# A linear layer with summed quantized adapters: 8 KB pieces, and the weights as the moving operand

**Trace summary.** How to read it: one execution, slowest core, us unless ns; L and a number is a source line. 1 busy time by engine, 2 the same in 40 slices (tenths; PEclk the granted TensorE clock), 3 DMA queues, 4 the chain that set the end, 5 groups by cost and what they waited for, 6 DMA issues and landing times.

```text
span 400.4 us, 2456 instructions
## 1 busy us (share of the span) xinstructions
PE 286.5 (72%) x848; PEld 149.2 (37%) x848; DVE 328.3 (82%) x311; ACT 66.2 (17%) x98; POOL 0.7 (0%) x6
## 2 busy tenths in 40 slices
PE   0053163799819991999369954998299909999994
PEld 0053163544414440544134422444244404444442
DVE  0466864999999999999999999999989999899600
ACT  1031231401201111111111211012101201111012
POOL 0000000000000000000000000000000000000000
PEclk9995865899957997799869995999599967999998
DMA  5999999999999999999999999999999999999974
GB/s 189 392 419 409 419 419 408 410 408 410 408 410 409 409 409 410 408 409 409 410 409 409 409 410 409 410 409 410 409 407 410 409 394 366 327 387 322 412 286 159
DMA packets 45454, 155.54 MB, mean 388 GB/s; under 512 B 2913, under 2 KB 4961, under 8 KB 44930
## 3 DMA queue, kind: packets, MB, share of 16 engines
q1 hardware_dynamic: 43952, 151.04, 96.1%
q10 hardware_dynamic: 1490, 4.35, 3.0%
HBM read 146.99 MB, written 8.39 MB: 388 GB/s over the span
## 4 chain that ended last, share of the span: by engine, by line
DMA 65%; DVE 16%; PE 16%; issue 1%; SPq 1%; ACT 0%; DVEq 0%
DMA ring<-_itok_Bx4096x_dram 65%; PE acc L257 14%; DVE W L212 8%; DVE odd L212 6%; DVE W L221 1%; PE acc L265 1%; PE turn L248 1%; SPq L140 0%; ACT WT L321 0%; ACT yT L327 0%; DVE W L198 0%; ACT xy L332 0%; SPq L147 0%; SPq L146 0%; DVE odd L208 0%
## 5 line engine op out<-in xcount | busy, mean ns | idle before, releaser
L257 PE MATMUL acc<-xT,WT 128*128 128x512 f32 x512 | 235.5, 616 | 1.2 <-ACT WT L321 1.2
L212 DVE SCALAR_TENSOR_TENSOR W<-ring,coef,W 128x1024 f32<-128x1024 int32 (+1 forms) x144 | 167.6, 1164 | 40.2 <-DMA ring<-_itok_Bx4096x_dram 33.5
L212 DVE SCALAR_TENSOR_TENSOR odd<-ring,coef,odd 128x1024 f32<-128x1024 int32 (+1 forms) x135 | 156.5, 1160 | 0.0
L257 PEld LDWEIGHTS acc<-xT,WT 128*128 128x128 f32 x512 | 99.4, 199 | 120.0 <-issue 116.4
L233 PE MATMUL turn<-ident,xy 128*128 128x128 f32 x128 | 23.2, 362 | 49.5 <-DMA xy<-in_x_dram 49.0
L327 ACT ACTIVATE yT<-acc,b_col 128x512 f32<-128x512 f32 x32 | 22.0, 687 | 196.5 <-PE acc L257 196.5
L248 PE MATMUL turn<-ident,W 128*128 128x128 f32 x64 | 14.1, 389 | 55.1 <-DVE W L221 54.8
L233 PEld LDWEIGHTS turn<-ident,xy 128*128 128x128 f32 x128 | 21.8, 195 | 50.6 <-DMA xy<-in_x_dram 28.7
L248 PEld LDWEIGHTS turn<-ident,W 128*128 128x128 f32 x64 | 11.2, 203 | 57.1 <-DVE W L221 56.2
L312 ACT COPY xT<-turn 128x1024 f32<-128x1024 f32 x16 | 15.8, 1014 | 50.7 <-PE turn L233 50.7
L321 ACT ACTIVATE WT<-turn,zp_sum 128x512 f32<-128x512 f32 x16 | 10.9, 688 | 70.0 <-PE turn L248 70.0
(11 more groups left out here) (11 smaller groups left out, 1.6 us busy)
## 6 DMA issues: line engine op xcount, KB each, us to landing
ring<-_itok_Bx4096x_dram SPq DMA_DIRECT2D x128, 1024.0 KB, 13.3
xy<-in_x_dram SPq DMA_DIRECT2D x4, 2048.0 KB, 22.5
out_dram<-xy SPq DMA_DIRECT2D x1, 6144.0 KB, 27.9
W<-in_L_cond_weight_dram ACTq DMA_DIRECT2D x8, 512.0 KB, 7.3
out_dram<-xy SPq DMA_DIRECT2D x4, 512.0 KB, 3.3
yT<-in_itok_Bx_dram ACTq DMA_DIRECT2D x1, 128.0 KB
scale_all<-in_condB_scale_dram SPq DMA_DIRECT2D x1, 16.0 KB, 4.9
zp_all<-in__lenS_dram ACTq DMA_DIRECT2D x1, 16.0 KB, 7.1
```

Of the source, the lines that this page charges most:

```text
L212: nc.vector.scalar_tensor_tensor(out=add_to, in0=ints, scalar=coef[:, i:i + 1], in1=add_to, op0=ALU.mult, op1=ALU.add).then_inc(summed, 1)
L257: mm = nc.tensor.matmul(acc[:, q, :], WT[:, b % 2, k, :], xT[:, k, q * BANK:(q + 1) * BANK], start=(k == 0), stop=(k == KT - 1))
```

**Starting point.**

| what | value |
|---|---|
| time, median of 3 runs | 402.73 us (402.66 to 402.92) |
| profiled execution: time, span | 402.41 us, 400.4 us |
| granted TensorE clock, mean | 0.869 |
| TensorE busy | 286.5 us (72%) |
| VectorE busy | 328.3 us (82%) |
| ScalarE busy | 66.2 us (17%) |
| moved by DMA | 155.54 MB, mean 388 GB/s |
| packets: all, those under 8 KB | 45454, 44930 |
| chain that ended last | DMA 65%, VectorE 16%, TensorE 16% |

**Computes.**

```python
dW = einsum('i,ijk->jk', scale * wscale, wq) + dot(scale, zp)      # wq: 32 x 1024 x 1024
W = weight + dW
b = bias + einsum('i,ij->j', scale * bscale, bq) + dot(scale, zp)
out = x + einsum('bsi,oi->bso', x, W) + b
```

**Modification.** Blocks 0 to 6 load each adapter's block with two neighbouring output rows on one partition, so that a piece is 8 KB; one adapter fills 64 partitions, and a tile holds two adapters, one on the lower and one on the upper 64. The last block has the same layout, with pieces of 2 KB as before. VectorE works on 2 x 1024 columns at once (2 x 512 in the last block) and keeps one sum instead of two, so that each operation waits for the one before it. The coefficients differ between the lower and upper 64 partitions. TensorE adds the two halves while it turns: it multiplies the sums by a 0/1 matrix named merge, once for each of the two rows, into the PSUM area where the plain weight (turned by a multiplication with the identity) and the identity already lie. In the product, xT is now stationary and 128 columns of WT move, so that tokens lie on the partitions; the bias is put into each bank first, by a product with 8 rows, and the turning back and ScalarE's bias step are gone. The transfers of x are issued after tiles 1, 4, 7 and 10 instead of 1, 5, 9 and 13.

```diff
+    whole = [(0, IN, j, 1) for j in range(N // PAIR)]
+    in_parts = [(k0, kc, j, 2) for k0, kc in HALVES for j in range(0, N // PAIR, 2)]
     tiles = [(b, *t) for b in range(NB) for t in (whole if b < MAIN else in_parts)]
...
+                b, k0, kc, j0, nj = tiles[j]
                 if j >= RING:
                     sp.wait_ge(summed, consumed[j - RING])
-                sp.dma_start(tile_view(j), wq[i0:i0 + ni, b * P:(b + 1) * P, k0:k0 + kc].rearrange("i p k -> p i k")
-                             ).then_inc(tile_loaded[j % RING], 16)
+                for n in range(nj):
+                    i0 = (j0 + n) * PAIR
+                    rows = wq[i0:i0 + PAIR, b * P:(b + 1) * P, k0:k0 + kc]
+                    sp.dma_start(tile_view(j)[:, n, :, :], rows.rearrange("a (r g) k -> a r g k", g=ROWS)
+                                 ).then_inc(tile_loaded[j % RING], 16)
...
-            x_every = 4
             for j in range(len(tiles)):
                 load_tile(j)
-                n, left = divmod(j, x_every)
+                n, left = divmod(j, X_EVERY)
...
+            nc.gpsimd.memset(merge[:, :, :], 0.0).then_inc(merge_filled, 1)
+            for g in range(ROWS):
+                for a in range(PAIR):
+                    pool.wait_ge(merge_filled, 1 + g * PAIR + a)
+                    nc.gpsimd.affine_select(out=merge[:, g, :], in_=merge[:, g, :], compare_op=ALU.not_equal,
+                                            fill=1.0, base=g - a * P, pattern=[[-1, P]], channel_multiplier=ROWS
+                                            ).then_inc(merge_filled, 1)
...
+            for j, (b, k0, kc, j0, nj) in enumerate(tiles):
+                total = sums[:, b % 2, :, k0:k0 + kc]
+                if j0 == 0 and k0 == 0 and b >= 2:
+                    dve.wait_ge(w_turned, (b - 1) * 2)
+                dve.wait_ge(tile_loaded[j % RING], 16 * sum(t[4] for t in tiles[j % RING:j + 1:RING]))
+                for n in range(j0, j0 + nj):
+                    ints = tile_view(j)[:, n - j0, :, :]
+                    if n == 0:
+                        nc.vector.tensor_scalar(total, ints, coef[:, n:n + 1], None, ALU.mult).then_inc(summed, 1)
                     else:
-                        add_to = odd[:, 0:kc] if i % 2 else part
+                        dve.wait_ge(summed, step)
                         nc.vector.scalar_tensor_tensor(
-                            out=add_to, in0=ints, scalar=coef[:, i:i + 1], in1=add_to,
+                            out=total, in0=ints, scalar=coef[:, n:n + 1], in1=total,
                             op0=ALU.mult, op1=ALU.add).then_inc(summed, 1)
                     step += 1
...
-                    nc.vector.tensor_tensor(part, part, odd[:, 0:kc], ALU.add).then_inc(summed, 1)
...
+            def turn_weight(b):
+                pe.wait_ge(weight_loaded, 16 * (b + 1))
+                if b >= 2:
+                    pe.wait_ge(WT_ready, (b - 1) * 2)
+                for k in range(KT):
+
+                    mm = nc.tensor.matmul(turn[:, b % 2, k * P:(k + 1) * P], w_rows[:, k * P:(k + 1) * P],
+                                          ident[:, :], start=(k % QT == 0), stop=False, skip_group_check=True)
+                nc.tensor.matmul(turn[:, b % 2, b * P:(b + 1) * P], ident[:, :], ident[:, :],
+                                 start=False, stop=False, skip_group_check=True)
+                mm.then_inc(weight_turned, 1)
+
+            def turn_sums(b, k0, kc):
 
                 pe.wait_ge(summed, min(n for (of, end), n in w_done.items() if of == b and end >= k0 + kc))
                 for k in range(k0 // P, (k0 + kc) // P):
-                    mm = nc.tensor.transpose(turn[:, b % 2, k * P:(k + 1) * P],
-                                             W[:, b % 2, k * P:(k + 1) * P], ident[:, :])
+                    for g in range(ROWS):
+                        mm = nc.tensor.matmul(turn[:, b % 2, k * P:(k + 1) * P], sums[:, b % 2, g, k * P:(k + 1) * P],
+                                              merge[:, g, :], start=False, stop=(g == ROWS - 1),
+                                              skip_group_check=True)
                 mm.then_inc(w_turned, 1)
+
+            def begin_bank(b, q):
+                if b:
+                    pe.wait_ge(y_ready, (b - 1) * Q + q + 1)
+                nc.tensor.matmul(as_tokens(q), ident[0:NB, b:b + 1].to_broadcast([NB, P]),
+                                 b_blocks[:, :].rearrange("n (t o) -> n t o", t=1).to_broadcast([NB, QT, P]),
+                                 start=True, stop=False, skip_group_check=True)
...
             def multiply(b, q, n, k0, kc):
                 pe.wait_ge(WT_ready, b * 2 + n + 1)
-                if k0 == 0 and b:
-                    pe.wait_ge(y_ready, (b - 1) * Q + q + 1)
-                for k in range(k0 // P, (k0 + kc) // P):
-                    mm = nc.tensor.matmul(acc[:, q, :], WT[:, b % 2, k, :], xT[:, k, q * BANK:(q + 1) * BANK],
-                                          start=(k == 0), stop=(k == KT - 1))
+                for t in range(QT):
+                    tok = (q * QT + t) * P
+                    for k in range(k0 // P, (k0 + kc) // P):
+                        mm = nc.tensor.matmul(acc[:, q, t * P:(t + 1) * P], xT[:, k, tok:tok + P], WT[:, b % 2, k, :],
+                                              start=False, stop=(k == KT - 1), skip_group_check=True)
                 if k0 + kc == IN:
                     mm.then_inc(bank_done, 1)
 
-            def turn_back(b, q):
-                pe.wait_ge(yT_ready, b * Q + q + 1)
-                for t in range(QT):
-                    mm = nc.tensor.transpose(acc[:, q, t * P:(t + 1) * P], yT[:, q % 2, t * P:(t + 1) * P],
-                                             ident[:, :])
-                mm.then_inc(y_turned, 1)
-
             for b in range(MAIN):
+                turn_weight(b)
+                for q in range(Q):
+                    begin_bank(b, q)
                 for part in HALVES:
-                    turn_weights(b, *part)
+                    turn_sums(b, *part)
+                if b == MAIN - 1:
+                    turn_weight(MAIN)
                 for q in range(Q):
                     if b == MAIN - 1 and q == Q - 1:
-                        turn_weights(MAIN, *LAST_PARTS[0])
+                        turn_sums(MAIN, *HALVES[0])
                     for n, part in enumerate(HALVES):
                         multiply(b, q, n, *part)
-                    if q:
-                        turn_back(b, q - 1)
-                if b < MAIN - 1:
-                    turn_back(b, Q - 1)
-
-            multiply(MAIN, 0, 0, *LAST_PARTS[0])
-            turn_back(MAIN - 1, Q - 1)
-            for q in range(1, Q):
-                multiply(MAIN, q, 0, *LAST_PARTS[0])
-            turn_weights(MAIN, *LAST_PARTS[1])
-            for q in range(Q):
-                multiply(MAIN, q, 1, *LAST_PARTS[1])
-                if q:
-                    turn_back(MAIN, q - 1)
-            turn_back(MAIN, Q - 1)
+            for n, part in enumerate(HALVES):
+                if n:
+                    turn_sums(MAIN, *part)
+                for q in range(Q):
+                    if n == 0:
+                        begin_bank(MAIN, q)
+                    multiply(MAIN, q, n, *part)
...
-            def take_product(b, q):
+            def take_result(b, q):
                 act.wait_ge(bank_done, b * Q + q + 1)
-                nc.scalar.activation(yT[:, q % 2, :], acc[:, q, :], ACT.Identity,
-                                     bias=b_col[:, b:b + 1]).then_inc(yT_ready, 1)
-
-            def take_result(b, q):
-                act.wait_ge(y_turned, b * Q + q + 1)
-                nc.scalar.copy(results(q, b), as_bank(q)).then_inc(y_ready, 1)
+                nc.scalar.copy(results(q, b), as_tokens(q)).then_inc(y_ready, 1)
```

More of the change, by code:

```diff
@@ L15 @@
 X_TILE = 4
+X_EVERY = 3
+PAIR = 2
+ROWS = 2
 def cond_linear_residual(nc: bass.Bass, x, scale, wq, wscale, bq, bscale, zp, weight, bias, out):
@@ L33, in cond_linear_residual @@
     MAIN = NB - 1
+    HALF = P // PAIR
     HALVES = [(0, IN // 2), (IN // 2, IN // 2)]
[L36 to L41, removed]
+    assert N % (2 * PAIR) == 0 and Q == 4 and KT == 8 and IN == OUT and PAIR * ROWS == 4
+    whole = [(0, IN, j, 1) for j in range(N // PAIR)]
+    in_parts = [(k0, kc, j, 2) for k0, kc in HALVES for j in range(0, N // PAIR, 2)]
     tiles = [(b, *t) for b in range(NB) for t in (whole if b < MAIN else in_parts)]
-    SLOT = max(kc * ni for _, _, kc, _, ni in tiles)
     consumed, w_done = [], {}
     step = 0
-    for b, k0, kc, i0, ni in tiles:
-        step += ni + (k0 == 0 and i0 == 0)
+    for b, k0, kc, j0, nj in tiles:
+        step += nj
         consumed.append(step)
-        if i0 + ni == N:
-            step += 1
+        if (j0 + nj) * PAIR == N:
             w_done[b, k0 + kc] = step
@@ L65, in sem @@
             return ctx.enter_context(nc.semaphore(name))
```

(109 more changed lines are left out.)

**Effect.** Change in run time: +551.9%.

The changed kernel takes 2625.28 us (median of 4 runs, 2623.1 to 2627.36) where the kernel before took 402.7 in the same comparison: a ratio of 6.5185, 95% interval 6.5104 to 6.5265. The profiled execution has a span of 2621.3 us. The work did not grow to match: VectorE is busy 297.6 us (328.3 before), TensorE 367.1 (286.5), and the bytes moved are 155.75 MB (155.54). What fell is the rate of the DMA, from a mean of 388 GB/s to 59.

The account below looks back on a forecast made before the run. It took the wq transfer at 409 GB/s to bound the kernel until block 6's last sum at 330.8 us, then TensorE's chain. 8 us less before and 6 more after gave 400.5 us, range 394 to 408.

Parts of the forecast that it names:

- the named way to the slow side: After block 6: TensorE weight loads, 0.19 us alone, do not hide behind 128 columns, giving 411 us; slower overall had chance 0.32.
- second term: After block 6's last sum: 14 us of new TensorE work against 7.7 us that go, net about 6 us longer.
- The gain before the last sum of block 6: Up to 331 us: 8 KB pieces 1.7 to 3.5% faster, saving 5 to 10, say 8, of 287 us of transfer.
- the room that was forecast: VectorE before 331 us: 2048 columns take at most two of 1.28 us, 16 a block 41 us or less.
- TensorE's longer end: From block 6's last sum to the last copy, TensorE's chain grows by about 6 us net.
- The products of the two blocks: Last two blocks: four 128-column products take 0.44 us together, like one of 512 columns, if weight loads stay hidden.
- Turning the sums: Last two blocks: 64 new TensorE instructions, 0.11 us each, double at first at the lower clock, 8 to 9 us.
- beginning four banks: Last two blocks: new TensorE work to begin four banks, 3.4 us.
- the weight: Last two blocks: new TensorE work for the weight, 2 us.
- The steps that went: Last two blocks: turning back (8 x 0.44), first turning 1.97, two later of 0.45, last bias copy and turn; 7.7 us.
- the rival of the prediction: Weight loads not hidden: 0.02 us more on each of some 512 product instructions after block 6, 411 us.
- 8 less, 6 more: Whole kernel: 8 us saved before block 6's last sum, 6 us added after it; slightly faster, chance of faster 0.58.

**Why the prediction was wrong.**

**The main cause: wq came through two DMA engines instead of sixteen.** In the changed kernel the source of a tile's transfer has the two adapters as its outermost dimension. In a stretch of nothing but wq the DMA was busy 12.5% of sixteen engines' time, with two packets under way at almost any moment, at 53 GB/s instead of 409; VectorE got a 1 MB tile every 19.70 us, and 128 of them make 2522 of the 2621 us. Three runs show that the dimension does it. With the 64 row pairs outermost, and bytes, 8 KB pieces and (in blocks 0 to 6) one transfer a tile as in the changed kernel, the rate was 420 GB/s and the time 402.48 us; only the partitions that an adapter's rows go to changed with it. The kernel before, given a source with 2 outermost, took 2648.73 us, and with 8 outermost 741.03 (50.2% of the engines, 211 GB/s).

The Trainium skill states this rule (DMA: Bandwidth & Descriptors, section "Why a DMA increments its semaphore by 16 and not by 1"): a transfer goes to the largest number of engines, at most 16, that divides the slowest dimension of both sides. The traces agree for 2 (12.5%) and 8 (50.2%), and for 64 outermost (98.3%).

**The step that failed** is one that the prediction took without saying so: that the transfer of blocks 0 to 6 would go on at the old rate, and a little above it for larger pieces. It priced the size of the pieces and did not look at how the transfer is shared out. The trace before could not show a rate for such a source, since each large transfer in it had 128 outermost; but the diff's change of the outermost count from 128 to 2 was there to be read. The range, 394 to 408 us, had no room for it, and the named way to the slow side (weight loads of TensorE that do not hide, 411 us) was another matter.

The other steps can be judged only in the run with 64 outermost, which has all sixteen engines. That its 402.48 us lie in the forecast range says little for the sum, whose second term was too small by nearly half.

**The gain before the last sum of block 6 was sized rightly, for sixteen engines.** Forecast: 1.7 to 3.5% more rate than with 4 KB pieces, and block 6's last sum 8 us earlier. In the run with 64 outermost: 420 GB/s against 409, 2.7%, and 322.25 us against 330.84, 8.6 us earlier. No run changes the size of the pieces alone. 2.7% of the forecast's 287 us is 7.6; the adding of the odd sums, 1.23 us, is gone as well.

**VectorE had the room that was forecast.** An operation of 2048 columns takes 2.35 us, and in the run with 64 outermost VectorE was busy 87.34 us of 100, where the kernel before had 94.36. TensorE had less room than the forecast took for granted: it was busy 96.20 us of the same 100, and from 281 us on it and not the transfer set the pace, 41.5 us a block where the transfer needs 40.

**TensorE's longer end was right in kind and too small in size.** From the last sum of block 6 to the last copy's end the kernel before took 396.35 - 330.84 = 65.5 us; the run with 64 outermost took 398.74 - 322.25 = 76.5. That is 11 longer, not 6. The chain of the kernel before has these steps, among others:

```profile
332.86 15.68 PE acc L257 x32
348.53 0.44 PE acc L265 x4
348.97 6.87 PE acc L257 x16
```

The products of the two blocks were forecast to cost the same; they took 58.2 us and not 57.2 on the chain (at the higher clock 0.112 us an instruction, 64 in 7.15, where a quarter of a 512-column one is 0.107). Turning the sums took 6.44 + 1.79 + 1.80 = 10.0 us and not 8 to 9, beginning four banks 4.2 and not 3.4; the weight took the 2 that were forecast. The steps that went had stood on the chain for 6.9 us and not 7.7: the forecast counted the last turning back twice, and another one took place while TensorE waited for ScalarE. The last 0.6 us is TensorE's own earlier work, which it had to finish first. So weight loads do hide behind 128 columns, but for 0.004 us an instruction, and the rival of the prediction (0.02 us each) did not come true. The 0.44 us that the prediction took for four instructions of 128 columns is their step in this chain; the row that it names shows 0.60.

So the sum "8 less, 6 more" describes a kernel whose transfer is spread, and there it came to 8.6 less and 11 more. The profiled execution of that kernel, its slowest at 404.0 us, has a span of 402.1 us against 400.4 and so shows no gain; the median of seven, 402.48, is 1 us below the 403.49 of the kernel before, by either count the same within 2%.

**What to carry to other kernels.**

When a diff changes a transfer's access pattern, read the outermost dimension of both sides before anything else: with 2 there the rate fell to 53 GB/s, in pieces of 8 KB and of 4 KB alike, and with 8 to 211, in proportion to the count. A DMA share of the profile that stands still at a simple fraction (an eighth, a half), while an engine waits for every tile, is the sign of it. Putting the long dimension outermost (row pairs, then adapters) brought the rate back here without giving up one transfer a tile. That run left the coefficients and the merge matrix as they were; for the right sums they have to follow the rows to their new partitions.

**What the runs showed of the hardware that was not expected.**

Sixteen busy engines are not yet full speed. With 16 outermost and 8 rows inside, so that each stretch of 8 rows in a transfer takes every sixteenth row, the kernel before was at 261 GB/s and 582.05 us with a DMA share of 100%; a packet of 4 KB took 0.26 us. With the rows in order and the same number of transfers it was at 409 GB/s and 405.89 us, and a packet took 0.16 us. The order of the rows, or the sharing among the engines that comes with it, did that; which of them, and through which part of the memory, was not tried.

The changed kernel with one transfer for each adapter, each on 64 partitions in 8 KB pieces, was at 289 GB/s, and its executions spread from 569.62 to 631.5 us; its cause stays open, except that the pieces alone are not it, which went at 420 GB/s on 128 partitions. The Trainium skill (SBUF — State Buffer, section "Door 1: The DMA port swizzle") says that partitions 0 to 63 reach half of the ports through which DMA writes, and 64 to 127 the other half; that could fit this run, but none here tests it.

On two engines the size of the pieces made hardly a difference: 53 GB/s with 8 KB in the changed kernel, 53 with 4 KB in the kernel before with 2 outermost, and 51 with the 2 KB pieces of the changed kernel's last block. On sixteen, 8 KB gave 420 (64 outermost) and 4 KB gave 409 (the kernel before).
